# Mixture of experts: one gather for two short slot tiles, and scatters that add into one row a token

**Profiler page.** The page is one execution under the profiler, slowest core; times in us unless marked ns, Lnnn a source line. Parts: engine busy times, 40 slices in busy tenths (PEclk is TensorE's granted clock), DMA queues, the critical chain, the costliest instruction groups (busy, mean ns, idle before and its releaser), DMA issues.

```text
span 143.6 us, 2949 instructions
## 1 busy us (share of the span) xinstructions
PE 121.3 (84%) x875; PEld 92.1 (64%) x875; DVE 95.4 (66%) x461; ACT 58.2 (41%) x160; POOL 62.9 (44%) x89
## 2 busy tenths in 40 slices
PE   6997999999999989978847899992998999999100
PEld 2346976777887667766525576671664999998100
DVE  0497699967999898988996277530413995029950
ACT  0367587663799333532433234504032100003660
POOL 7083246659941000000067775677773640007830
PEclk9999999999999999999999999999559999999855
DMA  3990000000783810000166415121111005990065
GB/s 99 234 338 17 0 0 0 7 0 0 284 302 75 204 27 5 0 5 2 40 198 178 121 47 157 26 47 46 46 48 34 12 0 146 222 219 1 0 146 146
DMA packets 16693, 12.49 MB, mean 87 GB/s; under 512 B 1644, under 2 KB 15598, under 8 KB 16674
## 3 DMA queue, kind: packets, MB, share of 16 engines
q1 hardware_dynamic: 11490, 6.89, 18.8%
q0 software_dynamic: 1600, 3.61, 8.4%
q10 hardware_dynamic: 3584, 1.77, 6.0%
HBM read 7.37 MB, written 5.05 MB: 86 GB/s over the span
## 4 chain that ended last, share of the span: by engine, by line
PE 47%; DVE 14%; DMA 14%; issue 8%; POOL 6%; ACT 5%; POOLq 1%; ACTq 1%; SPq 1%; DVEq 0%
DMA y<-ytab 8%; PE bank L1076 7%; PE bank L1081 7%; PE bank L1230 5%; PE bank L1009 4%; DMA ytab<-ye,dst 3%; PE bank L1219 3%; PE bank L1220 3%; DMA x_in<-in_L_attn_x 3%; PE bank L1036 3%; PE bank L1096 3%; PE bank L1051 3%; PE bank L1027 3%; POOL rstd L395 2%; DVE junk L923 2%
## 5 line engine op out<-in xcount | busy, mean ns | idle before, releaser
L455 POOL DMA_INDIRECT xg<-htab,tok x15 | 15.0, 999 | 35.1 <-DVE tok L930 31.0
L395 POOL TENSOR_TENSOR rstd<-var,half 128x4 f32<-128x4 f32 x16 | 17.0, 1062 | 28.8 <-DVE var L653 20.9
L560 ACT ACTIVATE gu<-bank 128x256 f32<-128x256 f32 x32 | 13.8, 442 | 19.9 <-PE bank L1081 19.9
L1076 PE MATMUL bank<-hT,w1s 128*128 128x256 f32 x64 | 20.3, 399 | 0.0
L1081 PE MATMUL bank<-hT,w3s 128*128 128x256 f32 x64 | 19.6, 387 | 0.0
L469 POOL DMA_INDIRECT ytab<-ye,dst x15 | 15.9, 1059 | 7.2 <-issue 3.7
L1009 PE MATMUL bank<-idle 128*128 128x512 bf16 x63 | 16.9, 420 | 1.2 <-DVE idle L659 1.2
L1230 PE MATMUL bank<-w2e,gue 128*128 128x128 f32 (+1 forms) x60 | 12.9, 335 | 2.8 <-DVE gue L971 2.8
L1118 PE MATMUL bank<-w2m,gu 128*128 128x128 f32 x128 | 14.5, 276 | 0.8 <-DVE gu L978 0.8
L1118 PEld LDWEIGHTS bank<-w2m,gu 128*128 128x128 f32 x128 | 14.4, 192 | 0.9 <-issue 0.9
L971 DVE TENSOR_TENSOR gue<-sile,bank 128x320 f32<-128x320 f32 x10 | 4.8, 487 | 15.3 <-ACT sile L579 15.1
(11 more groups left out here) (166 smaller groups left out, 219.8 us busy)
## 6 DMA issues: line engine op xcount, KB each, us to landing
ytab<-zeros POOLq DMA_DIRECT2D x8, 256.0 KB, 4.0
htab<-h SPq DMA_DIRECT2D x4, 264.0 KB, 5.1
y<-ytab ACTq DMA_DIRECT2D x2, 512.0 KB, 8.0
y<-ytab SPq DMA_DIRECT2D x2, 512.0 KB, 9.5
out<-x_in SPq DMA_DIRECT2D x7, 128.0 KB, 2.5
w1e<-in_L_ffn_ew SPq DMA_DIRECT2D x5, 128.0 KB, 2.1
w3e<-in_L_ffn_ew SPq DMA_DIRECT2D x5, 128.0 KB, 2.4
w2e<-in_L_ffn_ew SPq DMA_DIRECT2D x5, 128.0 KB, 2.4
```

Of the source, the lines that this page charges most:

```text
L395: g_.tensor_tensor(rstd[k][:, q], var[k][:, q], half[:], ALU.pow).then_inc(s_r[k], 1)
L455: g_.indirect_dma_start(out=xg[0:rows, k, m, :], out_offset=None, in_=htab[:, :], in_offset=bass.IndirectOffsetOnAxis(ap=rows_at[0:rows, m ...
L560: s_.activation(gu[:, at, half_], bank[UP_BANK[u]][:, 0:256], ACT.Silu)
L1076: t_.matmul(bank[UP_BANK[u]][:, 0:256], w1s[:, k // HB, 128 * (k % HB):128 * (k % HB) + 128], hT[:, at:at + 256], start=True, stop=True)
```

**Old kernel.**

| what | value |
|---|---|
| time, median of 3 | 145.8 us (145.31 to 146.96) |
| the profiled execution's own time | 145.47 us |
| its span in the trace | 143.6 us |
| PE busy | 121.3 us, 84% |
| DVE busy | 95.4 us, 66% |
| POOL busy | 62.9 us, 44% |
| gathers (L455) | 15, 15.0 us on POOL |
| scatters (L469) | 15, 15.9 us on POOL |
| loads of the table, from issue to landing | 512 KB each, 8.0 us (ACT's queue), 9.5 us (SP's queue) |

**Task.**

```python
x = x + layernorm(dilated_attention(layernorm(x)))
x = x + layernorm(ffn(layernorm(x)))

def ffn(flat):                                   # 16 experts, 2 a token
    logits = flat @ gate_w
    scores = softmax(logits) + gate_b
    _, topi = top_k(scores, 2)
    weights = take_along_axis(logits, topi)
    capacity = ceil(2048 * 2 / 16 * 1.25)        # 320
    def per_expert(gid, w1, w3, w2):
        match = topi == gid
        w_tok = sum(where(match, weights, 0), -1)
        vals, idx = top_k(where(match.any(-1), w_tok, -inf), capacity)
        y = (silu(flat[idx] @ w1) * (flat[idx] @ w3) @ w2) * where(valid, vals, 0)
        return idx, y
    out = zeros_like(flat).at[idxs].add(ys)      # sum over the experts
    return out + mean over 2 shared experts of swiglu(flat)
```

**Change tried.** The third tiles of two experts (64 rows each) lie side by side in one tile of 128 rows and are gathered by one DMA, counted on the even expert's semaphore. The odd expert's third tile is in partitions 64 to 127: its slots are taken 64 earlier, and its scatter writes 128 rows, of which the first 64 go to spare rows. The result table has one row for each token and 1,024 spare rows; scatters add to it. A slot without a token goes to a spare row. Since two experts can add to the same row, the scatters of an expert wait until those of the expert before have landed. `ye` has four buffers. The load takes 2,048 rows instead of 4,096, and the sum of two choices is left out.

```diff
-        ytab = nc.dram_tensor("ytab", [2 * N, D], f32).ap()
+        ytab = nc.dram_tensor("ytab", [N + SPARE, D], f32).ap()
-        ye = sb("ye", [128, 2, 3, D])
+        ye = sb("ye", [128, AHEAD, 3, D])
...
+        def own_rows(m, k):
+            return slice(0, SLOT_ROWS[m]) if m < 2 or not k % 2 else slice(128 - SLOT_ROWS[m], 128)
+        def slots(m, k):
+            return slice(128 * m, 128 * m + 128) if m < 2 or not k % 2 else slice(CAP - 128, CAP)
+        def gathered(j, k):
+            return loaded(j, k) if not k % 2 else 32 // AHEAD * (j - k) + 32
...
-                eng.dma_start(tiles(y)[r2][rp], tiled(ytab[:, :])[r2][rp]).then_inc(s_yl[rp], 16)
+                eng.dma_start(tiles(y[:, 0:NT, :])[r2][rp], tiled(ytab[0:N, :])[r2][rp]).then_inc(s_yl[rp], 16)
...
+            def gather_pair(j, k):
+                if isinstance(j, int) and j == 0:
+                    pool.wait_ge(s_tok, 2 + START)
+                else:
+                    with pool.If(j + 1 < n):
+                        pool.wait_ge(s_tok, j + 2 + START)
...
+                gather_rows(rows_at, 3 * k + 2, k)
...
             def scatter(j, k):
                 this = pool.compute_val(j + 1 + START)
+                added = pool.compute_val(24 * (j + k % 2) + ZEROED)
                 pool.wait_ge(s_sct[0], ZEROED)
                 pool.wait_ge(s_dst, this)
+                pool.wait_ge(s_sct[1 - k % 2], added)
                 pool.wait_ge(s_y1, this)
-                for m, rows in enumerate(SLOT_ROWS):
+                for m in range(3):
+                    rows = own_rows(m, k).stop
                     if m == 1:
                         pool.wait_ge(s_sct[1], ZEROED)
                         pool.wait_ge(s_yc, this)
                     g_.indirect_dma_start(
                         out=ytab[:, :], out_offset=bass.IndirectOffsetOnAxis(ap=dst[0:rows, k, m:m + 1], axis=0),
-                        in_=ye[0:rows, k % 2, m, :], in_offset=None,
-                        bounds_check=last_result, oob_is_err=False).then_inc(s_sct[k % 2], 16)
+                        in_=ye[0:rows, k, m, :], in_offset=None,
+                        compute_op=ALU.add).then_inc(s_sct[k % 2], 16)
...
-            gather(0, 0), gather(1, 1)
-            for k in range(2, AHEAD):
-                with pool.If(n > k):
-                    gather(k, k)
+            gather(0, 0), gather_pair(0, 0), gather(1, 1)
+            with pool.If(n > 2):
+                gather(2, 2), gather_pair(2, 2)
+            with pool.If(n > 3):
+                gather(3, 3)
             with pool.If(n > AHEAD):
-                gather(AHEAD, 0)
+                gather(AHEAD, 0), gather_pair(AHEAD, 0)
...
             def weigh(j, k):
                 ac.wait_ge(s_ed, j + 1 + START)
-
-                ac.wait_ge(s_sct[k % 2], 24 * (j - k % 2) + ZEROED)
...
-            q = group(B - 1, True)
-            dv.wait_ge(s_yl[1], 32)
-            v.tensor_tensor(y[:, q, :], y[:, q, :], y[:, NT + q.start:NT + q.stop:2, :], ALU.add).then_inc(s_y3, 1)
...
-                choices = 2 if g < B - 1 else 1
...
-                    for c in range(choices):
-                        last = t_.matmul(bank[SUM_BANK[g]][:, 128 * i:128 * i + 128], ident, y[:, c * NT + t, :],
-                                         start=False, stop=i == 3 and c == choices - 1)
+                    last = t_.matmul(bank[SUM_BANK[g]][:, 128 * i:128 * i + 128], ident, y[:, t, :],
+                                     start=False, stop=i == 3)
```

More of the change, by code:

```diff
@@ L40 @@
 ZEROED = 64
+SPARE = 1024
 AHEAD = 4
@@ L54 @@
 C_SLOT = C_SPREAD + E
-C_GBASE = C_SLOT + 3
+C_GBASE = C_SLOT + 4
 C_CBASE = C_GBASE + 1
@@ L78, in constants @@
         c[:, C_SLOT + k] = p + 128 * k
+    c[:, C_SLOT + 3] = p + CAP - 128
     c[:, C_GBASE] = CAP * (p // CH)
@@ L207, in build @@
         tokf = sb("tokf", [128, 3 * (E + AHEAD + 1)])
-        idx = sb("idx", [128, AHEAD, 3], i32)
+        idx = sb("idx", [128, AHEAD * 3], i32)
         ne1 = sb("ne1", [128, AHEAD, 3])
         dst = sb("dst", [128, AHEAD, 3], i32)
+        spare = sb("spare", [128, AHEAD, 3])
         wdiff = sb("wdiff", [128, AHEAD, 3])
         wslot = sb("wslot", [128, AHEAD, 3])
-        xg = sb("xg", [128, AHEAD, 3, HW])
+        xg = sb("xg", [128, AHEAD * 3, HW])
         w1e = sb("w1e", [128, AHEAD, H])
@@ L293, in build @@
         s_idx, s_dst = sem("index_copied"), sem("destinations_ready")
+        s_spare = sem("spare_rows_ready")
+        s_idx2 = sem("paired_index_copied")
         s_gt, s_gtc = sem("gathered_transposed"), sem("gathered_T_copied")
@@ L316, in places, with columns, full_columns, paired_column @@
                 from_(i, 0)
+        def columns(k):
+            first = 3 * k - k % 2
+            return slice(first, first + 3)
+        def full_columns(k):
+            return slice(3 * k, 3 * k + 2)
+        def paired_column(k):
+            return 3 * (k - k % 2) + 2
+        def place_of(m, k):
+            return 3 * k + m if m < 2 else paired_column(k)
+        def own_rows(m, k):
[4 more added lines that the diff above has]
+            return loaded(j, k) if not k % 2 else 32 // AHEAD * (j - k) + 32
         def loaded(j, k):
@@ L349, in _ @@
             sp.sem_inc(s_idx, AHEAD + 1)
+            sp.sem_inc(s_idx2, AHEAD)
             sp.dma_start(cst[:, 128:C_ALL], consts[:, 128:C_ALL]).then_inc(s_const, 16)
@@ L435, in _, with gather_rows @@
             n = in_use(pool)
-            last_token, last_result = pool.to_reg(N), pool.to_reg(2 * N - 1)
+            last_token = pool.to_reg(N)
+            def gather_rows(rows_at, place, counted):
+                g_.indirect_dma_start(
+                    out=xg[:, place, :], out_offset=None, in_=htab[:, :],
+                    in_offset=bass.IndirectOffsetOnAxis(ap=rows_at, axis=0),
+                    bounds_check=last_token, oob_is_err=False).then_inc(s_gat[counted], 16)
             def gather(j, k):
@@ L443, in gather @@
                 if early:
-                    rows_at = tok[:, 3 * j:3 * j + 3]
+                    rows_at = tok[:, 3 * j:3 * j + 2]
                 else:
                     pool.wait_ge(s_tok, j + 1 + START)
-                    rows_at = idx[:, k]
-                    g_.tensor_copy(rows_at, tok[:, bass.ds(3 * j, 3)]).then_inc(s_idx, 1)
+                    rows_at = idx[:, 3 * k:3 * k + 2]
+                    g_.tensor_copy(rows_at, tok[:, bass.ds(3 * j, 2)]).then_inc(s_idx, 1)
                 pool.wait_ge(s_hw, 64)
@@ L451, in gather @@
                     pool.wait_ge(s_idx, j + 1)
-                for m, rows in enumerate(SLOT_ROWS):
-                    if early and m < 2:
+                for m in range(2):
+                    if early:
                         pool.wait_ge((s_tok0, s_tok)[m], j + 1 + START)
[L455 to L458, removed]
+                    gather_rows(rows_at[:, m:m + 1], 3 * k + m, k)
+            def gather_pair(j, k):
[4 more added lines that the diff above has]
+                        pool.wait_ge(s_tok, j + 2 + START)
+                pool.wait_ge(s_gt, j + 2 - AHEAD + START)
+                pool.wait_ge(s_dst, j + 2 - AHEAD + START)
+                early = isinstance(j, int)
+                if early:
+                    rows_at = tok[:, 3 * j + 2:3 * j + 3]
+                else:
+                    rows_at = idx[:, 3 * k + 2:3 * k + 3]
+                    g_.tensor_copy(rows_at, tok[:, bass.ds(3 * j + 2, 1)]).then_inc(s_idx2, 2)
+                pool.wait_ge(s_hw, 64)
+                if not early:
+                    pool.wait_ge(s_idx2, j)
+                gather_rows(rows_at, 3 * k + 2, k)
             def scatter(j, k):
                 this = pool.compute_val(j + 1 + START)
+                added = pool.compute_val(24 * (j + k % 2) + ZEROED)
                 pool.wait_ge(s_sct[0], ZEROED)
                 pool.wait_ge(s_dst, this)
+                pool.wait_ge(s_sct[1 - k % 2], added)
                 pool.wait_ge(s_y1, this)
-                for m, rows in enumerate(SLOT_ROWS):
+                for m in range(3):
+                    rows = own_rows(m, k).stop
                     if m == 1:
@@ L485, in scatter_and_gather @@
                     gather(j + AHEAD + 1, (k + 1) % AHEAD)
+                    if k % 2:
+                        gather_pair(j + AHEAD + 1, (k + 1) % AHEAD)
             places(pool, n, scatter_and_gather)
@@ L582, in weigh @@
                 ac.wait_ge(s_ed, j + 1 + START)
-                ac.wait_ge(s_sct[k % 2], 24 * (j - k % 2) + ZEROED)
                 ac.wait_ge(s_dst, j + 1 + START)
-                for m, rows in enumerate(SLOT_ROWS):
-                    last = s_.activation(ye[0:rows, k % 2, m], bank[6][0:rows, 128 * m:128 * m + 128], ACT.Identity,
-                                         scale=wslot[0:rows, k, m:m + 1])
+                for m in range(3):
+                    rows, at = own_rows(m, k).stop, place_of(m, k) - columns(k).start
```

(64 more changed lines are left out.)

13 lines of the change are left out of this document (5 added, 8 removed).

**Forecast.** GpSimd's indirect DMAs and the table's load were to set the end: last landing 7.5 us later (first two terms together), load 4.5 us less, sums 1.2 us less, in all +1.8 us; predicted 147.5 us, range 143.6 to 151.5.

**Effect.** The edit cost 9.5% of the run time.

Beside each other the changed kernel took 160.02 us (median of 4, 159.72 to 161.12) and the kernel before 146.38 us (median of 4): a ratio of 1.0954, with a 95% interval of 1.086 to 1.1048. The forecast was 147.5 us. One and the same kernel takes some per cent longer in executions that show a lower mean granted clock of TensorE (the kernel before, on one chip: 143.96 us at 0.974, 148.26 us at 0.947), so a ratio compares the fast executions of each kernel, while medians and ranges take in all.

A forecast was written before the change was run, and what follows sets the result against it.

The forecast's parts named there:

- second term: First scatter to last landing: scatters landing expert by expert take 5.6 us each against 3.9, 28 us for five, plus 1.5 us.
- first term: GpSimd's gathers: two fewer save 2.6 us, but the first paired gather waits for a list; first scatter 1.8 us later.
- third term: Load of the result table at the end: half the bytes, 6.8 us in place of 11.28 us, so 4.5 us less.

**Why the direction was right and the size wrong.**

**What the kernel lost on.** The main cause is that the scatters add, and must wait for each other in order to add. From the first scatter to the last landing there were 23.78 us before and 40.29 us after, 16.5 us more, while the whole span grew by 14.1 us. With plain scatters in the changed kernel, the wait kept, it took 149.0 us in place of 160.0 us; with adding scatters to separate rows, the wait gone, it took 149.5 us. From the first scatter to the issue of the load, a kernel with paired gathers and four buffers but neither cost has 22.3 us, adding alone gives 30.2 us, the wait alone 30.5 us, both 40.4 us. So in this stretch adding and waiting cost about 8 us each, and 2 us more when together. In the time of the whole kernel, taking one of them away gives back 10.5 to 11 us, and taking away both no more (149.8 us, with the whole table loaded), since other steps then end last.

**The step that failed** is the second term of the sum, the time from the first scatter to the last landing: 5.6 us an expert, 28 us for five, and 1.5 us for issues stretched by VectorE, 29.5 us in all where 40.29 us were measured. The mechanism, a landing in series for each expert, was right; all its parts were too small:

| part | forecast | measured |
|---|---|---|
| one issue to the next | 1.3 us | 1.87 us (an issue of 1.57 us in place of 0.98, and 0.30) |
| landing of the last scatter | 2.7 us | 3.28 us (mean of 2.90, 3.92, 3.41, 3.23, 2.94) |
| landing to the next expert's first issue | 0.3 us | 0.83 us |
| stretched by VectorE's products, in all | 1.5 us | 1.7 us (an issue of 3.29 us in place of 1.57) |

Five times (2 x 1.87 + 3.28), four times 0.83 and 1.7 us make 40.1 us; the trace has 40.29 us. (An expert's last issue lies within its landing, which counts from the start of the issue.) Of the 10.8 us beyond the forecast, the ten issues are 5.7 us, the landings 2.9 us and the waits behind them 1.8 us. So a good half was lost on the issue: the forecast let adding lengthen the landing alone and kept the plain scatter's price for GpSimd's part. That price could not be read from the kernel before, which has no adding DMA; a range that ended at 151.5 us did not allow for it. The 0.3 us from landing to issue came from back-to-back issues, which wait for nothing; behind a real wait GpSimd needs 0.83 us.

**The first term** said that the first paired gather (one DMA for the third tiles of two experts) waits until 78.3 us for the second expert's token list, that everything behind it comes 2.5 us later, and that the first scatter starts 1.8 us later. The first scatter came 1.44 us later, of which 1.17 us lay ahead of the first gather, so at most 0.3 us belong to the change, and that 1.44 is near 1.8 is luck. The reading was wrong: the list written at 77.75 us was the third expert's, and the second's was done by 75.4 us:

```profile
75.03 0.39 DVE L930 CAST tok<-tokf 128x2 int32<-128x2 f32 x1
```

The paired gather went out 0.30 us behind the issue ahead of it, without a wait. The wait came at the second pair: GpSimd sat idle for 4.22 us until the fourth expert's list was there, which used up the 2.6 us of the two gathers saved.

**The third term**, a load of half the bytes, held as a load: 6.8 us were forecast, and the last landing came 6.7 us after its issue, in place of 11.28 us. But from the scatters' last landing to the end only 3.85 us were saved, not the 5.7 us forecast (4.5 for the load, 1.2 for the sums). Before, the halves of the table landed about 4 us apart, the sums of the first two groups ran in that time (126.3 to 130.0 us), and 13.45 us followed the second half. Now all four groups follow the landing of the first half, which came 4.85 us after its issue, and take 16.7 us from there to the end. One part of that is the clock: TensorE, idle for 10.66 us before the sums, ran at a granted clock of 0.62 between 141 and 147 us (0.50, the lower of its two levels, in the first 1.1 us); with TensorE kept busy by matmuls on zeros the same sums had 1.00, and the stretch from load to end was 0.8 us shorter. The rest is work of the first two groups, which before ran while the second half was loaded.

**Off the path.** The change also made VectorE's unrolled loop longer. At the loop's end VectorE stood still for 7.0 us in place of 1.24 us. In the changed kernel this costs nothing that can be seen: with VectorE's code for the sixth to eighth experts, which are never entered, left out, the gap was short and the kernel took 162.8 us. Without adding and without waiting the gap does lie on the path: with the paired gathers and four buffers alone the ratio was 1.0188 (1.0122 to 1.0254). With that code left out as well it was 1.0141 (1.0026 to 1.0255), so how much time the gap costs there is not shown.

**What was sound in the change.** The forecast put the two added result buffers at nothing, since the scatters are last. In the changed kernel that held. But in the kernel before the scatters themselves had waited for ScalarE and its buffers, 2.89 us ahead of the last expert's. With four buffers alone that wait is gone, and from the first scatter to the issue of the load there are 22.3 us in place of 23.9 us; in the time of the kernel a gain is not shown (144.28 to 150.22 us, beside 143.96 to 148.26 us). Half the bytes in the load, reached with float16 rows and no adding, gave 0.9725 (0.9644 to 0.9807) together with the buffers, rows in the order of the load and a TensorE kept busy; the same kernel with f32 rows gave 0.9924 (0.9874 to 0.9974). The price is the rounding of the experts' rows.

**What to carry to other kernels.**

Before scatters are made to add, price three things, not one: the issue on GpSimd, the landing, and the wait that an order of additions puts between them; here they took 18 us between the first scatter and the load, where half a load gave back 3.85 us. To load less, make the rows smaller before making them shared. And when an unrolled loop with a run-time count is left early, look at the idle time behind it: code that is never executed can leave an engine standing for microseconds (6.86 us here).

**What the runs showed of the hardware.**

**An adding scatter costs GpSimd more.** A scatter of 128 rows of 512 bytes took 0.97 to 1.02 us to issue plain and 1.56 to 1.63 us when adding, in runs that differ in nothing else; 64 rows took 0.91 and 1.44 us. From issue to landing the median was 2.3 us plain and 3.2 us adding.

**Jumping over code.** Forty instructions that are never entered raised VectorE's stop at the end of the loop from 1.24 us to 6.86 us. The Trainium skill's page "Runtime: NRT & Kernel Launch" (section "Instruction fetch mechanics") says that a taken branch to code outside of the window that is held forces a fetch by DMA before execution goes on. The trace agrees: the stop consists of two waits of 3.05 and 3.28 us, one behind the branch and one behind the loop's line, and between 110 and 118.5 us the DMA queues that the profile calls instruction queues moved 6 packets. Which engine they were for is not shown.

**VectorE's products and GpSimd's issues.** While VectorE multiplied 128 x 512 tiles without a pause, most plain issues grew from 0.97 to about 1.5 us. Four issues that began during the products, right behind a wait for a landing, lasted much longer and ended 0.8 to 1.5 us after the last product: 3.29 us in the changed kernel, 3.31 us with plain scatters, 3.19 us with TensorE kept busy, 6.33 us with the short code. The Trainium skill's page "SBUF — State Buffer" (section "SBUF: two separate sides") says that VectorE and GpSimd share a pair of ports as an exclusive lock: of a VectorE instruction with two inputs in SBUF and a GpSimd operation that reads SBUF, the one that starts first has the pair for the whole instruction, and the other blocks fully. The four issues look like that in part, but one product lasts about 0.6 us (16 in 9.7 us), and the longest issue outlasted eight of them. And issues that began during the products behind a wait for ScalarE took only 1.34 us (the kernel before) and 1.47 us (the first expert's scatters ahead of the fifth's gathers), so what decides between the two is open.

**Bytes more than pieces.** The last landing of the 2 MB load came 11.3 us after its issue in pieces of 512 bytes, and after 9.5, 11.0 and 10.5 us in three traces with pieces of 4 KB; for 1 MB it was 6.7 us in pieces of 512 bytes and 7.0 us in pieces of 2 KB.
